# A graph network's sort on one core: one-hots from products of squared distances and Relu, in place of compares of spread rows

## The chip, the cores and the metric

The kernel runs on one core of a Trainium2 chip. The metric is the device time of one execution in microseconds (us). TensorE multiplies matrices, VectorE and ScalarE work on elements, GpSimd issues the scatters here, SyncE (SP) issues most of the DMAs.

## The reference

Four graph layers run over the same graph of 12,500 nodes and 412,500 edges, ordered by destination. Each gathers the features of the edges' sources, transforms them, and sums them by destination. Cut to what the sort serves:

```python
msg = jnp.einsum('emh,eh->em', A, h_src)              # layer 0, A chosen by edge type
m = jax.ops.segment_sum(msg, edge_dst, num_segments=n_nodes)
...
m = jnp.einsum('ei,eio->eo', feat[src], w)            # layer 1
neigh = jax.ops.segment_sum(m, dst, num_segments=num_nodes)
...
agg = jax.ops.segment_sum(msg * norm[:, None], dst, num_segments=num_nodes)   # layers 2 and 3
```

## The kernel before

Gathers and sums are done as matrix products with one-hot matrices. A first stage, `sort_pass`, makes these one-hots once and writes them to DRAM (`stream`, `tail`); all four layers read them back.

`sort_pass` takes the destinations in 98 blocks of 128 nodes, four blocks to a quad, 25 quads. For a quad, `one_quad` goes over the quad's edges in steps (175 in all): ScalarE makes keys (`make_keys`), VectorE compares them (`find`) and works out where each edge goes (`place`), TensorE counts (`count`), and GpSimd scatters the edges' records to DRAM (`rec`) by 20 indirect DMAs a step. A ring of eight places holds the steps on their way: keys for a further step wait until GpSimd has freed a place (`scattered`). When a quad's records have all been scattered, SP loads them block by block (`load_records`, into `recb`), the one-hots are built in `made`, and SP stores them (`store`).

A block has 40 tiles of 128 edges. Each tile needs three window one-hots of the source code (39 tiles times `SPREAD` = 3, and one more for the tile of self edges), one of the destination with edges in rows (`ST_SEL`) and its transpose (`ST_SELT`), all in 8-bit floats. Before the change, `turn` on TensorE spreads a tile's destinations and codes over all partitions (a product with the identity), ScalarE copies four tiles at a time from PSUM to SBUF (`take_rows`: 10 groups of destinations, 10 of codes), VectorE compares the spread rows with node numbers (line 932) and code numbers (lines 941 and 943), TensorE transposes the finished selects, and ScalarE copies these 10 groups to `made` (line 711). The 30 groups go through two PSUM buffers (`ps_rows`). `count_sources` and `split_sources` add a histogram on the way.

The order is fixed by the program of each engine. VectorE, ScalarE and TensorE each do the steps of quad n+1 and then the four blocks of quad n:

```python
with pe.Fori(0, QUADS - 1) as n:
    one_quad(n + 1)
    for q in range(Q):
        turn(n * Q + q, q & 1)
        count_sources(n * Q + q, q & 1)
```

SP does the attribute loads of quad n+1 (`load_attrs`) and then, in `move_blocks`, two record loads and, for each block of quad n, the store and the record load of the block two further on. The store waits until VectorE has finished the block (`built`) and ScalarE has taken all of its groups (`rows_taken`). `recb`, `made` and `code` have two places each. After the loop ScalarE, SP and VectorE fill the last steps of the ring with pads, and the last two blocks follow.

Of the kernel before, what the change touches and what calls it, by code (L numbers as in the profile page):

```python
# [17 lines left out]
F16, F8 = mybir.dt.float16, mybir.dt.float8e4  # L18
# [4 lines left out]
P = 128  # L23
# [447 lines left out]
def sort_pass(nc, m, e, attr, rec, stream, tail):  # L471

    with ExitStack() as ctx:
# [41 lines left out]
        ps_late_all = pb("ps_late", [P, 512])  # L515
        ps_late_sums = ps_late_all[:, 0:Q * (C + 1)].rearrange("p (q c) -> p q c", q=Q)
# [8 lines left out]
         dve_passed, pe_passed, act_passed, sel_t_made, codes_used, sources_taken, ends_made, ends_summed, hist_done) = (  # L525
# [4 lines left out]
                "act_passed", "sel_t_made", "codes_used", "sources_taken", "ends_made", "ends_summed", "hist_done"))  # L530
        landed = [m.dma_sem(f"sort_landed{k}") for k in range(2)]
        attr_in, rec_in, stored, wiped = (m.dma_sem(f"sort_{n}") for n in ("attr_in", "rec_in", "stored", "wiped"))
        LINKS = 14
        READY = 4 + 2 * C + Q
        ROW_GROUPS = NT // 4
        GROUPS_ALL = 3 * ROW_GROUPS
        THIRD = GROUPS // 3
# [26 lines left out]

        with nc.Block() as block:
            @block.sync
            def _(sp):
                rows = attr.rearrange("(t p) f -> p t f", p=P)

                def load_attrs(n):  # L570
                    i0, i1 = quad_range(sp, n)
                    t0 = first_tiles(sp, n)
                    with sp.Fori(i0, i1) as i:
                        sp.wait_ge(attr_in, i * (16 * Q))
                        sp.sem_inc(sp_passed, 1)
                        sp.wait_ge(scattered, i + 1)
                        sp.sem_inc(sp_passed, 1)
                        for q in range(Q):
                            sp.dma_start(ring[:, place_of(i), q, :, 0:D].squeeze(1),
                                         rows[:, tiles(t0[q] + local(i, i0) * C, C), :]).then_inc(attr_in, 16)  # L580

                def load_records(b, n, q):
# [6 lines left out]
                                 [bass.ds(n, 1), :, :, :].squeeze(0)).then_inc(rec_in, 16)  # L589

# [10 lines left out]
                def move_blocks(n, blocks):  # L601
# [5 lines left out]
                    for q in range(blocks):  # L607
                        store(n * Q + q, q & 1)
# [10 lines left out]
                with sp.Fori(i0, i1) as i:  # L619
# [4 lines left out]
                    for q in range(Q):  # L624
                        sp.dma_start(ring[:, place_of(i), q, :, 0:D].squeeze(1), rows[:, 0:C, :]).then_inc(attr_in, 16)
# [38 lines left out]
            def _(act):  # L664
# [30 lines left out]
                def take_rows(b, h):  # L695
                    for n in range(GROUPS_ALL):
                        at = 4 * (n % ROW_GROUPS)
                        act.wait_ge(rows_ready, b * GROUPS_ALL + n + 1)
                        if n < ROW_GROUPS:
                            if n == 0:  # L700
                                act.wait_ge(sel_t_made, b)
                            nc.scalar.copy(rows_dst[:, at:at + 4, 0:P], ps_rows[:, n & 1, :, :]).then_inc(rows_taken, 1)  # L702
                        elif n < 2 * ROW_GROUPS:
                            if n == ROW_GROUPS:
                                act.wait_ge(codes_used, b)
                            nc.scalar.copy(rows_code[:, at:at + 4, :], ps_rows[:, n & 1, :, :]).then_inc(rows_taken, 1)
                        else:
                            if n == 2 * ROW_GROUPS:
                                act.wait_ge(stored, b * 32 + 32)
                            act.sem_inc(act_passed, 1)  # L710
                            nc.scalar.copy(hots(h)[:, ST_SEL + at * P:ST_SEL + (at + 4) * P].rearrange("p (k n) -> p k n", n=P),
                                           ps_rows[:, n & 1, :, :], saturate=False).then_inc(rows_taken, 1)
# [11 lines left out]
            def _(pe):  # L724
# [30 lines left out]
                def turn(b, h):  # L755
                    pe.wait_ge(codes_made, b + 1)
                    for n in range(GROUPS_ALL):
                        pe.wait_ge(rows_taken, b * GROUPS_ALL + n + 1)
                        if n == 2 * ROW_GROUPS:
                            pe.wait_ge(sel_t_made, b + 1)  # L760
                        if n >= 2 * ROW_GROUPS:
                            pe.sem_inc(pe_passed, 1)
                        for k in range(4):
                            j = 4 * (n % ROW_GROUPS) + k
                            if n < 2 * ROW_GROUPS:
                                what = 1 - n // ROW_GROUPS
                                last = mm(ps_rows[:, n & 1, k, :], code[:, h, what, j:j + 1].to_broadcast([P, P]),  # L767
                                          m.ident_h[:, :], start=True, stop=True)
                            else:
                                last = mm(ps_rows[:, n & 1, k, :], hots(h)[:, ST_SELT + j * P:ST_SELT + (j + 1) * P],  # L770
                                          m.ident_b[:, :], start=True, stop=True)
# [8 lines left out]

                mm(hist, m.zeros[:, 0:P], m.zeros[:, 0:BLOCKS], start=True, stop=False, skip_group_check=True)
                pe.sem_inc(ends_summed, 2)
                one_quad(0)
# [12 lines left out]
            def _(dve):  # L796
# [12 lines left out]
                for q in range(Q):  # L809
                    v.tensor_scalar(key_bias[:, :, q], m.minus_first[:, 0:QUADS], 3.0 * NT, -float(q * P * NT), ALU.mult, ALU.add)\  # L810
                        .then_inc(ring_made, 1)
                dve.wait_ge(ring_made, READY)
# [99 lines left out]
                def build(b, h):  # L912
# [5 lines left out]
                    v.tensor_copy(code[:, h, 0, :], recb[:, h, :, D + 1:D + 2].squeeze(2))  # L918
                    v.tensor_scalar(code[:, h, 1, :], recb[:, h, :, D + 2:D + 3].squeeze(2), m.minus_first[:, bass.ds(b, 1)],  # L919
                                    None, ALU.add).then_inc(codes_made, 1)  # L920
# [6 lines left out]
                                    recb[:, h, :, D + 3:D + 4].to_broadcast([P, NT, TYPES]), ALU.is_equal, saturate=False)  # L927
                    dve.wait_ge(rows_taken, b * GROUPS_ALL + ROW_GROUPS + 2)
                    dve.sem_inc(dve_passed, 1)
                    sel_t = now[:, ST_SELT:ST_SELT + NT * P].rearrange("p (j n) -> p j n", n=P)  # L930
                    for js in (slice(0, NT - 1), slice(NT - 1, NT)):
                        last = v.tensor_scalar(sel_t[:, js, :], rows_dst[:, js, 0:P], m.node[:, 0:1], None, ALU.is_equal,
                                               saturate=False)
                    last.then_inc(sel_t_made, 1)
                    hot3 = now[:, 0:GROUPS * SPREAD * P].rearrange("p (j k n) -> p j k n", k=SPREAD, n=P)
                    for w in range(3):
                        js = slice(w * THIRD, (w + 1) * THIRD)
# [1523 lines left out]
```

## Time and profile before

| what | us |
|---|---|
| median of three runs (15356.47 to 15392.07) | 15357.72 |
| the profiled execution | 15369.46 |
| its span in the trace | 15367.7 |
| VectorE busy in it | 12428.4 |
| TensorE busy | 11675.6 |
| ScalarE busy | 7640.8 |
| GpSimd busy | 4796.6 |

The shares of busy time are means over many stages: the sort is the first third, and the engines' shares there are others than in the layers behind it. A line "L941" of the profile is line 941 of the kernel; PE is TensorE, PEld its weight loads, DVE VectorE, ACT ScalarE, POOL GpSimd, SPq the queue of SyncE. Behind a bar or in brackets stands the idle time of the engine just before the instruction, and what ended it.

### The profile page before, as it was taken

How to read it: one execution, taken by the hardware profiler on the slowest of the kernel's cores; microseconds unless marked ns; L12 is line 12 of the kernel's file. 1: busy time of each engine (PE TensorE's matmuls, PEld its weight loads, DVE VectorE, ACT ScalarE, POOL GpSimd, SP SyncE). 2: the span in 40 equal slices, each digit the busy share in tenths (PEclk: the TensorE clock that was granted, in tenths of full speed). 3: DMA queues.
4: the chain of work that ended last, by engine and by line, in shares of the span. 5: the costliest groups of instructions: out<-in, count | busy, mean ns of one | idle time of the engine just before them, and what ended most of it. 6: DMA issues, size and time to landing. Idle time of an engine off the chain costs nothing. (4 is left out here: it accounts for less than half of the span.)

```text
span 15367.7 us, 448340 instructions
## 1 busy us (share of the span) xinstructions
PE 11675.6 (76%) x153933; PEld 9020.5 (59%) x153934; DVE 12428.4 (81%) x20485; ACT 7640.8 (50%) x16914; POOL 4796.6 (31%) x4771
## 2 busy tenths in 40 slices
PE   1444444444444499789999979979969999999998
PEld 0233333333333366578888856656648888888886
DVE  4677777777777688778888878878869999999998
ACT  2333433334333366556666646656635555555554
POOL 1777777777777400011111100000001111111111
PEclk9555555555555599999999989999989999999998
DMA  8223333323333387622222258868853232322222
GB/s 229 74 85 89 92 92 92 89 85 92 92 92 92 111 228 228 189 100 110 105 104 107 108 167 235 236 193 235 235 123 86 83 85 85 85 82 82 83 82 68
DMA packets 1708076, 1893.32 MB, mean 123 GB/s; under 512 B 979785, under 2 KB 1415579, under 8 KB 1682683
## 3 DMA queue, kind: packets, MB, share of 16 engines
q1 hardware_dynamic: 1588957, 1851.74, 40.6%
q0 software_dynamic: 116864, 39.75, 1.6%
q14 instruction: 148, 1.21, 0.0%
q10 hardware_dynamic: 2078, 0.15, 0.0%
q8 instruction: 29, 0.48, 0.0%
HBM read 1443.55 MB, written 447.40 MB: 123 GB/s over the span
## 5 line engine op out<-in xcount | busy, mean ns | idle before, releaser
L655 POOL DMA_INDIRECT rec<-sort_ring,sort_idx x3520 | 3671.2, 1043 | 1523.3 <-issue 1404.6
L1299 DVE TENSOR_TENSOR e_full<-e_feats,e_masks 128x3840 bf16<-128x3840 bf16 x1179 | 2525.1, 2156 | 337.0 <-ACT e_feats L1257 275.8
L1212 PE MATMUL e_acc<-e_full,e_sel 128*128 128x384 bf16 (+1 forms) x11760 | 2120.0, 327 | 252.2 <-DVE e_full L1299 251.8
L1448 PE MATMUL e_acc<-e_outer,e_sel 128*128 128x272 f32 x7840 | 1897.4, 397 | 3.9 <-DVE e_outer L1543 3.9
L767 PE MATMUL sort_ps_rows<-ident_h,sort_code 128*128 128x128 f16 x7840 | 1067.3, 308 | 993.8 <-DVE sort_code L919 820.6
L1255 ACT CAST e_masks<-e_kind 128x1280 bf16<-128x1280 fp8e4 x1179 | 1482.6, 1258 | 614.1 <-DVE e_full L1299 565.4
L941 DVE TENSOR_SCALAR sort_made<-sort_rows_code,code_of 128x1664 fp8e4<-128x1664 f16 x882 | 1642.9, 1936 | 0.0
L1448 PEld LDWEIGHTS e_acc<-e_outer,e_sel 128*128 128x128 f32 x7840 | 1460.4, 190 | 281.5 <-issue 4.1
L1212 PEld LDWEIGHTS e_acc<-e_full,e_sel 128*128 128x128 fp8e4 x11760 | 1060.4, 97 | 913.8 <-issue 278.6
L767 PEld LDWEIGHTS sort_ps_rows<-ident_h,sort_code 128*128 128x128 f16 x7840 | 682.5, 132 | 1370.4 <-issue 756.0
L732 PE MATMUL sort_ps_count<-sort_hot,upper_b 128*128 x400 | 232.9, 582 | 1340.5 <-DVE sort_hot L824 1340.5
L1543 DVE TENSOR_TENSOR e_outer<-e_recb,e_feats 128x2720 f32<-128x2720 f32 x393 | 1173.2, 2985 | 0.5 <-issue 0.5
L1199 PEld LDWEIGHTS e_got<-own,e_hot 128*128 128x128 fp8e4 x34578 | 1034.9, 95 | 212.2 <-issue 98.8
L2018 ACT CAST sheaf_xt<-sheaf_ps_xt 102x512 bf16<-102x512 f32 x981 | 574.0, 585 | 1139.0 <-PE sheaf_ps_xt L2092 1121.6
L1199 PE MATMUL e_got<-own,e_hot 128*128 128x48 bf16 x34578 | 1063.5, 183 | 57.0 <-DMA e_hot<-stream 48.2
L702 ACT CAST sort_rows_dst<-sort_ps_rows 128x512 f16<-128x512 f32 x980 | 526.3, 586 | 1132.3 <-PE sort_ps_rows L767 1130.2
L2119 PE MATMUL sheaf_ps_v<-w3v,sheaf_hid 128*128 128x32 f32 x7840 | 1066.5, 281 | 0.6 <-ACT sheaf_hid L2023 0.6
L670 ACT ACTIVATE sort_keys<-key,sort_key_bias x800 | 173.0, 287 | 1758.6 <-POOLq L651 1360.6
L2119 PEld LDWEIGHTS sheaf_ps_v<-w3v,sheaf_hid 128*128 128x128 f32 x7840 | 983.5, 197 | 62.5 <-issue 6.5
L2143 PE MATMUL sheaf_by_src<-sheaf_msg,sheaf_hot_t 128*128 128x16 bf16 x33939 | 1007.6, 169 | 1.6 <-issue 1.6
L2143 PEld LDWEIGHTS sheaf_by_src<-sheaf_msg,sheaf_hot_t 128*128 128x128 bf16 x33939 | 971.8, 96 | 1.7 <-issue 1.7
L2023 ACT ACTIVATE sheaf_hid<-sheaf_ps_h,b 128x512 f32<-128x512 f32 x981 | 674.1, 687 | 534.1 <-PE sheaf_ps_h L2101 532.7
(451 smaller groups left out, 23058.4 us busy)
## 6 DMA issues: line engine op xcount, KB each, us to landing
e_hot<-stream SPq DMA_DIRECT2D x888, 480.0 KB, 3.9
stream<-sort_made SPq DMA_DIRECT2D x98, 2568.0 KB
e_sel<-stream SPq DMA_DIRECT2D x1176, 160.0 KB, 2.9
e_st<-stream SPq DMA_DIRECT2D x99, 1888.0 KB, 7.3
sheaf_gather<-stream SPq DMA_DIRECT2D x393, 384.0 KB, 3.1
e_hot<-stream SPq DMA_DIRECT2D x294, 448.0 KB, 3.6
tail<-sort_made SPq DMA_DIRECT2D x98, 660.0 KB
sheaf_by_dst<-tail SPq DMA_DIRECT2D x491, 128.0 KB, 3.0
```

The source lines that it names most:

```text
L655: nc.gpsimd.indirect_dma_start(out=rec[q], out_offset=bass.IndirectOffsetOnAxis(ap=idx[:, s, q, c:c + 1], axis=0), in_=ring[:, s, q, c, :] ...
L767: last = mm(ps_rows[:, n & 1, k, :], code[:, h, what, j:j + 1].to_broadcast([P, P]), m.ident_h[:, :], start=True, stop=True)
L941: v.tensor_scalar(hot3[:, js, k, :], rows_code[:, js, :], m.code_of[:, k:k + 1], None, ALU.is_equal, saturate=False)
L1199: last = mm(got[q & 1][:, n * 3 * D:(n + 1) * 3 * D], now[:, at * P:(at + 1) * P], rows, start=k == 0, stop=k == spread - 1)
L1212: last = mm(acc[h][:, 0:cols_all], now[:, n * P:(n + 1) * P], full[q & 1][:, n, :], start=j == 0, stop=j == NT - 1)
L1255: nc.scalar.copy(masks[q & 1][:, :, :, :], kinds.unsqueeze(3).to_broadcast([P, BATCH, TYPES, D]))
L1299: v.tensor_tensor(full[q & 1][:, :, 0:cols].rearrange("p j (t k f) -> p j t k f", t=TYPES, k=3), feats[q & 1][:, :, :, :].unsqueeze(2).to_ ...
L1448: last = mm(acc[h][:, 0:cols], sel[q & 1][:, n, :], outer[q & 1][:, n, :], start=j == 0, stop=j == NT - 1)
L1543: v.tensor_tensor(outer[q & 1][:, :, :].rearrange("p j (w f) -> p j w f", f=D), recb[h][:, js, 0:AW].unsqueeze(3).to_broadcast(shape), fea ...
L2023: nc.scalar.activation(hid[k][:, :], ps_h[:, :], ACT.Relu, bias=m.b1[:, 0:1]).then_inc(hid_ready, 1)
L2119: last = mm(ps_v[:, at:at + 2 * D], hid[s & 1][:, c * P:(c + 1) * P], m.w3v[:, :], start=False, stop=True, skip_group_check=True)
L2143: last = mm(src_sums((5 * j >> 1) + r), now_t[:, c, r * P:(r + 1) * P], parts[:, p, c, 1, :], start=False, stop=False, skip_group_check=True)
```

## The change

The one-hot of a number x at the place p is Relu(1 - (x - p)^2), since x and p are whole numbers. The change makes that square on TensorE, from a short product: x^2 in two parts (a 16-bit high part and the rest) and x are three rows of the moving operand, and 1, 1 and 2p (with signs) the weights; p^2 comes in as ScalarE's bias column. For the selects with edges in rows the roles are exchanged, and five rows hold the parts of p^2 too.

Per block, VectorE now makes only the three columns of each tile (`cols`: x, the high part of x^2, and the rest). TensorE transposes them (two products), ScalarE copies them from PSUM (`cols_t`), SP writes them to a DRAM buffer (`lines`) and, when that has landed, reads them back as rows (`rows`) in three partitions. Then TensorE and ScalarE go over 50 groups of up to four tiles: 30 for the three windows, 10 for the transposed selects and 10 for the selects; ScalarE's activation writes the one-hots straight to `made`. VectorE's compares of rows (lines 932, 941, 943), the buffers `rows_code` and `rows_dst`, and the waits between VectorE and the other two engines in the middle of a block are gone. The weights and bias columns are made once at the start of the stage. The `fields` of the edges become 16-bit integers.

```diff
@@ sort_pass, memory and names
-        code = sb("code", [P, 2, 2, NT], F16)
-        rows_code = sb("rows_code", [P, NT, P], F16)
-        rows_dst = sb("rows_dst", [P, NT, P + 2], F16)
+        cols = sb("cols", [P, 2, 2, 3, NT], F16)
+        square = sb("square", [P, 2, NT])
+        cols_t = sb("cols_t", [3 * NT, 2, P], F16)
+        rows = [sb(f"rows{h}", [5, NT, 2, P], F16) for h in range(2)]
+        window = sb("window", [5, SPREAD + 1, P], F16)
+        window_sel = sb("window_sel", [5, P], F16)
+        window_bias = sb("window_bias", [P, SPREAD + 1])
...
+        ps_cols = ps_late_all[0:3 * NT, P:3 * P].rearrange("p (w n) -> p w n", w=2)
...
-        GROUPS_ALL = 3 * ROW_GROUPS
-        THIRD = GROUPS // 3
+        SEL_T = SPREAD * ROW_GROUPS
+        SEL = SEL_T + ROW_GROUPS
+        GROUPS_ALL = SEL + ROW_GROUPS
+        MIDDLE = SPREAD * P // 2
...
+        def tiles_of(n):
+            w, first = n // ROW_GROUPS, 4 * (n % ROW_GROUPS)
+            return w, first, min(4, (GROUPS if 0 < w < SPREAD else NT) - first)
@@ SP
+                def lay_rows(b, h):
+                    sp.wait_ge(cols_taken, b + 1)
+                    sp.sem_inc(sp_passed, 1)
+                    sp.wait_ge(rows_ready, b * GROUPS_ALL + GROUPS_ALL)
+                    sp.sem_inc(sp_passed, 1)
+                    sp.dma_start(lines[h].rearrange("r j w n -> (r j) w n"), cols_t[:, :, :]).then_inc(lines_out, 16)
+                    sp.wait_ge(lines_out, b * 16 + 16)
+                    sp.sem_inc(sp_passed, 1)
+                    sp.dma_start(rows[h][0:3, :, :, :], lines[h]).then_inc(rows_in, 16)
...
                     for q in range(blocks):
+                        lay_rows(n * Q + q, q & 1)
                         store(n * Q + q, q & 1)
@@ ScalarE, take_rows (the loop over groups is new as a whole)
+                    act.wait_ge(cols_turned, b + 3)
+                    act.wait_ge(lines_out, b * 16)
+                    nc.scalar.copy(cols_t[:, :, :], ps_cols).then_inc(cols_taken, 1)
+                    act.wait_ge(stored, b * 32 + 32)
+                    act.sem_inc(act_passed, 1)
...
                     for n in range(GROUPS_ALL):
...
+                        w, first, count = tiles_of(n)
+                        act.wait_ge(rows_ready, b * GROUPS_ALL + (n + 1 + 2 * GROUPS_ALL))
+                        act.sem_inc(act_passed, 1)
+                        if n < SEL_T and first + count == NT:
+                            nc.scalar.activation(now[:, (HOTS - 1) * P:HOTS * P], ps_rows[:, n & 1, count - 1, :], ACT.Relu,
+                                                 bias=window_bias[:, w:w + 1], saturate=False)
+                            count -= 1
...
+                        if n < SEL:
+                            last = nc.scalar.activation(out, ps_rows[:, n & 1, 0:count, :], ACT.Relu,
+                                                        bias=window_bias[:, w:w + 1], saturate=False)
+                        else:
+                            last = nc.scalar.activation(out, ps_rows[:, n & 1, 0:count, :], ACT.Relu, saturate=False)
+                        last.then_inc(rows_taken, 1)
@@ TensorE, turn
                     pe.wait_ge(codes_made, b + 1)
+                    pe.wait_ge(cols_taken, b)
+                    for what in range(2):
+                        last = mm(ps_cols[:, what, :], cols[:, h, what, :, :].rearrange("p r j -> p (r j)"), m.ident_h[:, :],
+                                  start=True, stop=True, skip_group_check=True)
+                    last.then_inc(cols_turned, 1)
+                    pe.wait_ge(rows_in, b * 16 + 16)
+                    pe.sem_inc(pe_passed, 1)
                     for n in range(GROUPS_ALL):
+                        w, first, count = tiles_of(n)
+                        what = int(w >= SPREAD)
                         pe.wait_ge(rows_taken, b * GROUPS_ALL + n + 1)
...
+                        if n < SEL:
+                            last = mm(ps_rows[:, n & 1, 0:count, :], window[0:3, w, :], rows[h][0:3, first:first + count, what, :],
+                                      start=True, stop=True)
+                        else:
+                            for k in range(4):
+                                last = mm(ps_rows[:, n & 1, k, :], rows[h][:, first + k, 1, :], window_sel[:, :],
+                                          start=True, stop=True)
                         last.then_inc(rows_ready, 1)
@@ VectorE, at the start (some 25 small operations follow the two fills)
+                v.memset(rows[0][:, :, :, :], 1.0)
+                v.memset(rows[1][:, :, :, :], 1.0).then_inc(ring_made, 1)
...
@@ VectorE, build
+                    dve.wait_ge(cols_turned, b + 1)
+                    x = cols[:, h, :, 2, :]
+                    v.tensor_scalar(x[:, 0, :], recb[:, h, :, D + 1:D + 2].squeeze(2), -float(MIDDLE), None, ALU.add)
+                    v.tensor_scalar(x[:, 1, :], recb[:, h, :, D + 2:D + 3].squeeze(2), m.minus_first[:, bass.ds(b, 1)], -1.0,
+                                    ALU.add, ALU.max).then_inc(x_made, 1)
+                    dve.wait_ge(x_made, b + 1)
+                    v.tensor_tensor(cols[:, h, :, 0, :], x, x, ALU.mult)
+                    v.tensor_tensor(square[:, :, :], x, x, ALU.mult).then_inc(squares_made, 1)
+                    dve.wait_ge(squares_made, b + 1)
+                    v.tensor_tensor(cols[:, h, :, 1, :], square[:, :, :], cols[:, h, :, 0, :], ALU.subtract).then_inc(codes_made, 1)
...
-                    dve.wait_ge(rows_taken, b * GROUPS_ALL + ROW_GROUPS + 2)
...
-                        last = v.tensor_scalar(sel_t[:, js, :], rows_dst[:, js, 0:P], m.node[:, 0:1], None, ALU.is_equal,
-                                               saturate=False)
...
-                            v.tensor_scalar(hot3[:, js, k, :], rows_code[:, js, :], m.code_of[:, k:k + 1], None, ALU.is_equal,
-                                            saturate=False)
...
@@ the DRAM buffers
+    lines = [dram(f"lines{h}", (3, NT, 2, P), F16) for h in range(2)]
```

## Rows read from the trace of the kernel before

**Rows 1.** The page's busy share in 40 equal slices of the span, in tenths, GpSimd.
```profile
POOL 1777777777777400011111100000001111111111
```

**Rows 2.** Groups by line, 300 to 5250 us: busy, mean ns | idle before, releasers.
```profile
L655 POOL DMA_INDIRECT rec<-sort_ring,sort_idx x3520 | 3671.2, 1043 | 1523.3 <-issue 1404.6 <-DMA rec<-sort_ring,sort_idx 115.0 <-DMA sort_ring<-in_attr 3.0
```

**Rows 3.** Timeline of GpSimd, its first scatter: start, length, instruction, [idle before].
```profile
306.90 1.15 POOL L655 DMA_INDIRECT rec<-sort_ring,sort_idx  x1 [303.18 <-issue]
```

**Rows 4.** Waits, 1000 to 5000 us: who waited for whom, total us, times, longest.
```profile
ACT sort_keys L670 <- POOLq L651: 1117.6, 62, 26.9
```

**Rows 5.** Timeline of VectorE over one quad.
```profile
2510.73 0.17 DVE L915 COPY sort_sources<-src_hi 128x15 bf16 x1 [0.24 <-issue]
...
2541.24 0.18 DVE L915 COPY sort_sources<-src_hi 128x15 bf16 x1 [0.24 <-issue]
...
2579.66 1.06 DVE L845 TENSOR_TENSOR sort_before<-sort_ps_count,sort_base 128x400 f32<-128x400 f32 x2 [2.57 <-PE sort_ps_count L735]
...
2620.06 0.18 DVE L885 TENSOR_TENSOR sort_idx<-sort_whole,sort_over 128x20 f32 x1 [0.26 <-DVEq L884]
2640.27 0.99 DVE L824 TENSOR_TENSOR sort_hot<-sort_keys,sort_row 128x800 f32 x1 [20.04 <-ACT sort_keys L670]
```

**Rows 6.** Groups by line and shape, VectorE, 300 to 5250 us.
```profile
L941 DVE TENSOR_SCALAR sort_made<-sort_rows_code,code_of 128x1664 fp8e4<-128x1664 f16 x882 | 1642.9, 1936 | 0.0
```

**Rows 7.** Timeline of ScalarE: spread rows, finished selects, and the next quad's keys.
```profile
2516.01 1.07 ACT L702 CAST sort_rows_dst<-sort_ps_rows 128x512 f16<-128x512 f32 x2 [0.21 <-PE sort_ps_rows L767]
...
2528.10 1.07 ACT L711 CAST sort_made<-sort_ps_rows 128x512 fp8e4<-128x512 f32 x2 [0.36 <-PE sort_ps_rows L770]
...
2568.74 0.86 ACT L670 ACTIVATE sort_keys<-key,sort_key_bias  x4 [6.09 <-issue]
```

**Rows 8.** Groups by line and shape, ScalarE, the whole span.
```profile
L2023 ACT ACTIVATE sheaf_hid<-sheaf_ps_h,b 128x512 f32<-128x512 f32 x981 | 674.1, 687 | 534.1 <-PE sheaf_ps_h L2101 532.7
...
L711 ACT CAST sort_made<-sort_ps_rows 128x512 fp8e4<-128x512 f32 x980 | 526.5, 586 | 183.8 <-PE sort_ps_rows L770 183.8
```

**Rows 9.** Groups by line and shape, TensorE, 300 to 5250 us; 480 columns each.
```profile
L732 PE MATMUL sort_ps_count<-sort_hot,upper_b 128*128 x398 | 231.7, 582 | 1329.0 <-DVE sort_hot L824 1329.0
```

**Rows 10.** Timeline of SP's queue: stores, and the writes at the sort's end.
```profile
2511.08 0.34 SPq L598 DMA_DIRECT2D stream<-sort_made  x1
...
5236.14 0.33 SPq L598 DMA_DIRECT2D stream<-sort_made  x1
...
5238.32 5.51 SPq L632 DMA_DIRECT2D rec<-sort_zero_rec  x4
```

**Rows 11.** Stretches: length, busy of PE PEld DVE ACT POOL, PEclk, DMA share, GB/s.
```profile
2520.00:2522.00 2.00, 1.63 (x14) 0.96 (x13) 2.00 (x1) 1.79 (x4) 1.02 (x2) 0.50 0.93 298
2522.00:2524.00 2.00, 1.81 (x16) 1.17 (x14) 2.00 (x2) 1.58 (x4) 1.70 (x2) 0.50 0.14 29
...
5245.00:5246.00 1.00, 0.00 (x0) 0.00 (x0) 0.00 (x0) 0.00 (x0) 0.00 (x0) 0.50 0.21 23
```

**Rows 12.** DMA issues of the whole span: count, KB each, median us to landing.
```profile
e_extra<-spill SPq DMA_DIRECT2D x294, 68.0 KB, 2.7
```

**Rows 13.** The four writes of sort_zero_rec, 10.5 KB each, behind the last store.
```profile
DMA to landing us min/median/max: 3.3/5.1/7.2
```

**Rows 14.** Timeline of VectorE: a fill of the set-up, first codes, last compare.
```profile
286.74 2.86 DVE L800 MEMSET sort_ring<- 128x3360 f32 x1 [0.65 <-issue]
...
500.57 0.26 DVE L919 TENSOR_SCALAR sort_code<-sort_recb,minus_first 128x40 f16<-128x40 f32 x1
...
5235.59 0.28 DVE L943 TENSOR_SCALAR sort_made<-sort_rows_code,code_of 128x128 fp8e4<-128x128 f16 x1
```

**Rows 15.** Timeline of VectorE and GpSimd side by side, at a block's start.
```profile
5175.75 3.75 DVE L908 TENSOR_TENSOR own<-sort_sources,iota 128x1470 fp8e4<-128x1470 bf16 x2
...
5175.92 2.35 POOL L655 DMA_INDIRECT rec<-sort_ring,sort_idx  x1 [0.30 <-issue]
...
5182.90 5.41 DVE L932 TENSOR_SCALAR sort_made<-sort_rows_dst,node 128x4992 fp8e4<-128x4992 f16 x1 [2.89 <-ACT sort_rows_dst L702]
5183.19 0.97 POOL L655 DMA_INDIRECT rec<-sort_ring,sort_idx  x1 [0.30 <-issue]
```

More of the change, by code:

```diff
@@ L468, in _, with sort_pass @@
                 v.memset(m.ones_b[:, :], 1.0)
-def sort_pass(nc, m, e, attr, rec, stream, tail):
+def sort_pass(nc, m, e, attr, rec, lines, stream, tail):
     with ExitStack() as ctx:
@@ L567, in _ @@
             def _(sp):
-                rows = attr.rearrange("(t p) f -> p t f", p=P)
+                edges = attr.rearrange("(t p) f -> p t f", p=P)
                 def load_attrs(n):
@@ L624, in _ @@
                     for q in range(Q):
-                        sp.dma_start(ring[:, place_of(i), q, :, 0:D].squeeze(1), rows[:, 0:C, :]).then_inc(attr_in, 16)
+                        sp.dma_start(ring[:, place_of(i), q, :, 0:D].squeeze(1), edges[:, 0:C, :]).then_inc(attr_in, 16)
                 move_blocks(QUADS - 1, BLOCKS - (QUADS - 1) * Q)
@@ new lines, in take_rows @@
+                    act.wait_ge(cols_turned, b + 3)
[3 more added lines that the diff above has]
+                    act.sem_inc(act_passed, 1)
+                    now = hots(h)
+                    by_window = now[:, 0:GROUPS * SPREAD * P].rearrange("p (j k n) -> p j k n", k=SPREAD, n=P)
+                    for n in range(GROUPS_ALL):
+                        w, first, count = tiles_of(n)
[5 more added lines that the diff above has]
+                            count -= 1
+                        if n < SEL_T:
+                            out = by_window[:, first:first + count, w, :]
+                        else:
+                            at = (ST_SELT if n < SEL else ST_SEL) + first * P
+                            out = now[:, at:at + 4 * P].rearrange("p (k n) -> p k n", n=P)
+                        if n < SEL:
[4 more added lines that the diff above has]
+                        last.then_inc(rows_taken, 1)
@@ L811, in _, with link @@
                         .then_inc(ring_made, 1)
+                v.memset(rows[0][:, :, :, :], 1.0)
+                v.memset(rows[1][:, :, :, :], 1.0).then_inc(ring_made, 1)
+                laid = [0]
+                def link(ins):
+                    laid[0] += 1
+                    ins.then_inc(line_made, 1)
+                    dve.wait_ge(line_made, laid[0])
+                starts = [1.0 - MIDDLE + w * P for w in range(SPREAD)] + [0.0]
+                for w, start in enumerate(starts):
+                    v.tensor_scalar(line_at[:, w:w + 1], m.ident[0:5, 2:3], 2.0 * start, None, ALU.mult)
+                    link(v.tensor_scalar(window_bias[:, w:w + 1], m.node[:, 0:1], start, None, ALU.add))
```

92 lines of the change are left out of this document (38 added, 54 removed).

## The prediction, made before the result was known

> **What bounds the kernel now.** I first read the page's busy shares by slice [rows 1]: GpSimd is busy at seven tenths from the second to the thirteenth of forty slices, and hardly later. This is the sort stage; what comes after it is untouched by the change. In the sort GpSimd issues 3520 scatters, 3671.2 us busy and 1523.3 us idle, 303.2 of these before the first [rows 2, 3]: 4891 us, or 1.39 us each. Hardly any of the idle time ends on another engine: 115 us on the scatters' own landing, the rest is GpSimd's own issue. A step has 20 scatters (27.9 us), a quad of four blocks has 7 steps, so GpSimd needs 195.6 us per quad, and a quad lasts that long. The list of waits agrees: between 1000 and 5000 us ScalarE waits 1117.6 us for GpSimd's sequencer [rows 4]. In VectorE's timeline of one quad [rows 5] a block takes 30.5 us from one sources copy to the next (2510.73, 2541.24), the seven steps of another quad run at 7 us each, then comes a wait of 20 us for keys, that is for a free place in the ring. So VectorE, ScalarE and TensorE together have about 20 us of slack per quad, and no more. Work taken off VectorE alone is off the path; work added to the chain that runs through ScalarE and TensorE is free up to 20 us per quad, 5 us per block.
>
> **What is removed.** Per block VectorE loses nine compares of 1.936 us [rows 6], one of 5.41 [rows 15] and two small ones of 0.3: 23.4 us of its 30.5. It keeps about 7 us and can run up to two blocks ahead. By itself this is worth nothing while GpSimd is the bound.
>
> **What is added, ScalarE and TensorE.** Both have 30 groups per block now; the change makes them 50 (30 of windows, 10 transposed selects, 10 selects), through the same two PSUM buffers. The pace is a loop: copy, wake, products, wake. Two copies take 1.07 us and the idle time before the next two is 0.21, so a pair of groups takes 1.28 us; where each group also counts up a semaphore on both engines, the idle time is 0.36 and a pair takes 1.43 [rows 7]. The new ScalarE part counts, the new TensorE part doesn't: half of the 0.15 us, 0.07. An activation with a bias column takes 0.687 us where the copy of the same size takes 0.586 [rows 8]: 0.10 more in each pair with a bias. One product of 512 columns I hold equal to the four of 128: 480 columns take 582 ns [rows 9], so 512 take 0.61 at the half clock that the stage is granted [rows 11], and the pair's 1.28 less a copy leaves 0.74 for four products and two wakes. So a pair takes 1.28 + 0.07 + 0.10 = 1.46 us for the 20 pairs with a bias and 1.36 for the other five; with 0.3 for the last tile, which is split off, a block's groups take 29.2 + 6.8 + 0.3 = 36.3 us. Bounds: 25 x 1.285 + 0.3 = 32.4, and 25 x (1.43 + 0.10) + 0.3 = 38.6. I take 36.3, since both additions have a row.
>
> **What is added, the round trip.** Before a block's first group, its codes are transposed, copied, written to DRAM and read back by SP. SP comes to that only after it has issued the store of the block before, and that store waits for the last group of that block. So nothing of the round trip lies beside groups: it is a gap of ScalarE and TensorE. I count from the end of the last group. SP issues the store 0.6 us later (VectorE's compares end 0.24 before 2510.73, the issue is at 2511.08; rows 5, 10), then the record load, then the write of the lines at about 2.8. The same queue now holds 3.2 MB of store and 0.4 of records: the DMA engines are full to 2522, 10.9 us behind the store's issue, and for the last store, which has no record load behind it, from 5236.14 to little past 5245, 9.4 us [rows 10, 11]. Does a small write wait behind these? The end of the sort shows it: four writes of 10.5 KB are issued from 5238.3 on; the longest takes 7.2 us, the shortest 3.3 [rows 13], and 5238.3 + 7.2 is the moment at which the store has drained. So: 0.6 + 10.9 + 1.0 for the write itself + 0.5 for SP + 3.0 for the load back + 0.8 for the first group's product with its two wakes = 16.8 us, and 15.3 where no record load lies between (the last block of a quad). Without queueing, the write issued at 2.8 and landed 2.7 later, the gap would be 2.8 + 2.7 + 0.5 + 3.0 + 0.8 = 9.8 us. I take the queue, by rows 13.
>
> The load back brings three rows of 20,480 bytes to three partitions, which no row of before resembles. 2.7 us, a load of 68 KB over many partitions [rows 12], is its low end, twice that the high one; I take 3.0, near the low end, as the bytes are no more. The Trainium skill ("DMA: Bandwidth & Descriptors", Why a DMA increments its semaphore by 16 and not by 1) says that such a DMA runs only on as many engines as divide its outer size, here three; by that page's 27 GiB/s per engine and 2 us of fixed cost I would estimate 2.7 us, which moves the sum by 0.3 x 98 blocks, 30 us down.
>
> **The step part of a quad.** The next quad's steps lie on the same chain, since all engines take them in program order between two quads' blocks. From ScalarE's last group: 6.1 us of register loads and 0.9 of keys [rows 7] (hidden today behind VectorE's compares, exposed now), 4.9 to the first placing, 47.7 for seven steps (from 2579.66 to the sixth index at 2620.24, plus 7.05; rows 5), 1.7 to the squares, 0.5 for two transposes, 0.5 for their copy, 0.5 for SP, 2.7 for the write with an empty queue, 0.5, 3.0 for the load, 0.8: 69.8 us to the next block's first group. SP's attribute and record loads meanwhile lie under it.
>
> **Sum.** A quad: 69.8 + 4 x 36.3 + 16.8 + 16.8 + 15.3 = 263.9 us. GpSimd's 195.6 fits inside and is no longer the bound. Set-up adds 15 us: two fills of 5120 words at 0.85 ns (the fill of 3360 takes 2.86 us, rows 14) and some 25 small linked operations at 0.25. The first codes come at 500.8 today [rows 14], so the first group starts at about 524; 145.2 + 48.9 end the first quad at 718, 23 quads x 263.9 = 6070 end at 6788; 32 us of pads and record loads, two blocks of 36.3 and 15.3 between them end at 6908. Today the last compare ends at 5235.9 [rows 14], and the same follows on it. That is 1672 us more: 15,369 of the profiled execution becomes 17,041, and less the 12 us by which that lies above the median, 17,030 us, 11% slower.
>
> Ends: pairs at 1.285, no queueing, a load of 2.7 and a step part of 68 make a quad of 68 + 129.6 + 3 x 9.5 = 226.1 and 16,110 us. Pairs at 1.53, a load of 5.4 and a step part of 72.2 make 72.2 + 154.4 + 19.2 + 19.2 + 17.7 = 282.7 and 17,490 us.
>
> **Rivals.** (1) The write of the lines isn't held behind the store: gaps of 9.8, a quad of 244.4, 16,560 us. For it: it is small. Against it: rows 13. (2) Round trip and pairs at their dear ends: 17,490 us. (3) GpSimd stays the bound, not slower: a quad must stay under 195.6, so a block with its gap under (195.6 - 69.8) / 4 = 31.5 us; there it decides. Then only set-up and a longer tail come on top, 25 us: 15,380, no change. Against it: ScalarE's bare 0.535 us per group (two in 1.07, rows 7) fills 26.8 of the 31.5 and leaves under 5 us for two DMAs one after the other, each 2.7 [rows 12]. (4) The compares hold GpSimd up now, and without them it is quicker: scatters take 1043 ns in the mean and 0.97 us undisturbed, 0.073 x 3520 = 257 us, and 15,120 us if (3) holds too. Against it: a scatter takes 2.35 us beside VectorE's sources compare, which stays, but 0.97 beside a compare that goes [rows 2, 15]. The Trainium skill ("GPSIMD Engine Reference", Specifications) says that GpSimd shares its SBUF interfaces with VectorE, in contention where VectorE has two SBUF inputs or a 2-port mode; the trace agrees: the sources compare has two inputs, the removed ones have one.
>
> **How the numbers follow.** The forecast as summed: 0.70. Rival 1: 0.16. Rival 2: 0.09. Rival 3: 0.03. Rival 4: 0.01, something else 0.01. The range goes from the low end to the high end, 16,110 to 17,490, and leaves out rivals 3 and 4. A measurement of this kernel tells some 0.3% from no change. Faster 0.01, same 0.03, slower 0.96.
>
> **What would show it.** ScalarE's groups in the sort should come in pairs of 1.36 to 1.46 us, with gaps of about 16 us between blocks, ended by TensorE, which itself waited for the DMA of the rows. The write of the lines should land some 9 us after its issue inside a quad and in under 3 us for a quad's first block. GpSimd should wait some 68 us per quad for indices or attributes, and the sort should end near 6910. VectorE's busy time should fall by 98 x 23.4 = 2290 us. I am wrong if GpSimd still issues without a break, or if the write of the lines passes the store.

## The result and the profile after

The changed kernel takes 17,160.96 us (median, 17,125.61 to 17,182.9), the kernel before 15,357.09 in the runs beside it: a ratio of 1.117, interval 1.1159 to 1.1188. The forecast was 17,030 with a range from 16,110 to 17,490.

| what | before | after |
|---|---|---|
| the profiled execution, us | 15369.46 | 17205.88 |
| end of the sort (VectorE's last addition to `deg`), us from the span's start | 5237.3 | 7007.2 |
| from there to the end, us | 10,130 | 10,197 |
| VectorE busy, us | 12428.4 | 10298.7 |
| ScalarE busy, us | 7640.8 | 9181.6 |
| GpSimd busy, us | 4796.6 | 4786.3 |

Of the 1836 us between the two profiled executions the sort takes 1770. The other 67 lie in work that the change doesn't touch; they are no part of what follows.

The page of the changed kernel: busy time and share of the engines, then GpSimd's busy share in 40 slices.

```profile
PE 13021.1 (76%) x150209; PEld 8776.1 (51%) x150210; DVE 10298.7 (60%) x19630; ACT 9181.6 (53%) x19070; POOL 4786.3 (28%) x4771
...
POOL 1646455464554645000111111000000111111111
```

Against [rows 1] GpSimd's even seven tenths have become four to six: it waits now. For what, its group says (300 to 7100 us, grouped by line and shape; the counterpart of [rows 2]):

```profile
L683 POOL DMA_INDIRECT rec<-sort_ring,sort_idx x3520 | 3666.5, 1042 | 3263.7 <-DMA sort_ring<-in_attr 1683.9 <-issue 1470.9 <-DMA rec<-sort_ring,sort_idx 108.9
```

As many scatters, as long each, but 1740 us more of idle time. Nearly all of it ends on a load of attributes: SP issues the loads for the next quad only behind the last store of this one, so this wait is the mark of a quad that ends late on the other engines. The list of waits, 400 to 7010 us (who waited for whom: total us, times, longest), shows what these engines wait for in turn:

```profile
DVE sort_hot L897 <- ACT sort_keys L698: 2331.8, 51, 97.1
POOL rec L683 <- DMA sort_ring<-in_attr: 1683.9, 41, 75.9
...
PE sort_ps_rows L806 <- DMA sort_rows<-lines: 1277.8, 98, 16.9
```

TensorE waits 98 times, once per block, for the rows to come back from DRAM, 13 us each. ScalarE's wait for GpSimd's sequencer, 1117.6 us in [rows 4], is down to 149.2 us in the whole sort. ScalarE's timeline over one quad shows both terms of the sum, the groups and the gaps (start, length, instruction, count, idle time before):

```profile
2946.69 1.27 ACT L745 ACTIVATE sort_made<-sort_ps_rows,sort_window_bias 128x512 fp8e4<-128x512 f32 x2 [6.53 <-PE sort_ps_rows L806]
...
2981.97 1.09 ACT L748 ACTIVATE sort_made<-sort_ps_rows 128x512 fp8e4<-128x512 f32 x2 [0.29 <-PE sort_ps_rows L810]
2984.02 0.37 ACT L726 CAST sort_cols_t<-sort_ps_late 120x256 f16<-120x256 f32 x1 [0.96 <-PE sort_ps_late L796]
3001.30 1.26 ACT L745 ACTIVATE sort_made<-sort_ps_rows,sort_window_bias 128x512 fp8e4<-128x512 f32 x2 [16.91 <-PE sort_ps_rows L806]
3002.77 1.26 ACT L745 ACTIVATE sort_made<-sort_ps_rows,sort_window_bias 128x512 fp8e4<-128x512 f32 x2 [0.21 <-PE sort_ps_rows L806]
...
3036.28 1.18 ACT L748 ACTIVATE sort_made<-sort_ps_rows 128x512 fp8e4<-128x512 f32 x2 [0.20 <-PE sort_ps_rows L810]
...
3055.03 1.26 ACT L745 ACTIVATE sort_made<-sort_ps_rows,sort_window_bias 128x512 fp8e4<-128x512 f32 x2 [16.24 <-PE sort_ps_rows L806]
...
3090.02 1.18 ACT L748 ACTIVATE sort_made<-sort_ps_rows 128x512 fp8e4<-128x512 f32 x2 [0.20 <-PE sort_ps_rows L810]
...
3106.24 1.26 ACT L745 ACTIVATE sort_made<-sort_ps_rows,sort_window_bias 128x512 fp8e4<-128x512 f32 x2 [13.71 <-PE sort_ps_rows L806]
...
3141.51 1.18 ACT L748 ACTIVATE sort_made<-sort_ps_rows 128x512 fp8e4<-128x512 f32 x2 [0.20 <-PE sort_ps_rows L810]
3152.45 0.87 ACT L698 ACTIVATE sort_keys<-key,sort_key_bias  x4 [9.77 <-issue]
...
3207.79 0.37 ACT L726 CAST sort_cols_t<-sort_ps_late 120x256 f16<-120x256 f32 x1 [38.63 <-PE sort_ps_late L796]
3215.13 1.26 ACT L745 ACTIVATE sort_made<-sort_ps_rows,sort_window_bias 128x512 fp8e4<-128x512 f32 x2 [6.97 <-PE sort_ps_rows L806]
```

Read from the end of a last group to the start of the next first one. Groups of the second block: 3001.30 to 3037.46, 36.2 us, in pairs of 1.47. Gaps: 2983.06 to 3001.30, 18.2; 3037.46 to 3055.03, 17.6; 3091.20 to 3106.24, 15.0. Step part: 3142.69 to 3215.13, 72.4. From 2946.69 to 3215.13 a quad lasts 268.4 us; the mean over 23 quads is 267.8 (the first blocks' copies of columns lie at 529.31 and 6688.78).

SP's timeline of the same quad shows what is in a gap:

```profile
2940.41 0.39 SPq L613 DMA_DIRECT2D lines<-sort_cols_t  x1
2942.09 0.25 SPq L616 DMA_DIRECT2D sort_rows<-lines  x1
2983.45 0.38 SPq L625 DMA_DIRECT2D stream<-sort_made  x1
2984.01 0.37 SPq L626 DMA_DIRECT2D tail<-sort_made  x1
2984.70 0.82 SPq L604 DMA_DIRECT2D sort_recb<-rec  x1
2985.79 1.07 SPq L613 DMA_DIRECT2D lines<-sort_cols_t  x1
2995.99 0.25 SPq L616 DMA_DIRECT2D sort_rows<-lines  x1
...
3092.77 0.91 SPq L613 DMA_DIRECT2D lines<-sort_cols_t  x1
3101.16 0.26 SPq L616 DMA_DIRECT2D sort_rows<-lines  x1
```

The read can be issued only when the write of the lines has landed. With nothing ahead of it on the queue that takes 1.7 us (2940.41 to 2942.09). Behind a store and a record load it takes 10.2 (2985.79 to 2995.99), behind a store alone 8.4. The same 60 KB thus wait some 7 to 8.5 us for what stands in front of them: 3.2 MB of store, and in two of the three gaps 0.4 MB of records.

### The profile page after: what moved, and what is told of

Same layout as the page of the kernel before. It is cut to its first block and busy times, and to the rows that moved or that the text cites. A ratio compares the mean times of both kernels' runs of the same rounds, so it can differ in the third digit from the quotient of the medians.

```text
span 17204.1 us, 449273 instructions
## 1 busy us (share of the span) xinstructions
PE 13021.1 (76%) x150209; PEld 8776.1 (51%) x150210; DVE 10298.7 (60%) x19630; ACT 9181.6 (53%) x19070; POOL 4786.3 (28%) x4771
## 5 line engine op out<-in xcount | busy, mean ns | idle before, releaser
L683 POOL DMA_INDIRECT rec<-sort_ring,sort_idx x3520 | 3666.5, 1042 | 3263.7 <-DMA sort_ring<-in_attr 1683.9
L806 PE MATMUL sort_ps_rows<-sort_rows,sort_window 3*128 3x512 f16 x3920 | 2274.3, 598 | 1869.4 <-DMA sort_rows<-lines 1277.8
L745 ACT ACTIVATE sort_made<-sort_ps_rows,sort_window_bias 128x512 fp8e4<-128x512 f32 x3920 | 2497.5, 677 | 1663.2 <-PE sort_ps_rows L806 1619.7
L806 PEld LDWEIGHTS sort_ps_rows<-sort_rows,sort_window 3*128 3x128 f16 x3920 | 388.1, 99 | 3724.7 <-ACT sort_made L745 2426.6
L897 DVE TENSOR_TENSOR sort_hot<-sort_keys,sort_row 128x800 f32 x200 | 198.4, 992 | 2444.4 <-ACT sort_keys L698 2341.6
L2358 DVE TENSOR_SCALAR sheaf_hot_t<-sheaf_codes,sheaf_code 128x384 bf16<-128x384 f16 x3829 | 935.4, 316 | 0.0
```

Source lines behind the costliest of these rows:

```text
L683: nc.gpsimd.indirect_dma_start(out=rec[q], out_offset=bass.IndirectOffsetOnAxis(ap=idx[:, s, q, c:c + 1], axis=0), in_=ring[:, s, q, c, :] ...
L745: last = nc.scalar.activation(out, ps_rows[:, n & 1, 0:count, :], ACT.Relu, bias=window_bias[:, w:w + 1], saturate=False)
L806: last = mm(ps_rows[:, n & 1, 0:count, :], window[0:3, w, :], rows[h][0:3, first:first + count, what, :], start=True, stop=True)
L2358: last = v.tensor_scalar(hot_t[SET[q]][:, c, :], codes[:, :], code[q][:, c:c + 1], None, ALU.is_equal)
```

## The experiments

All sort ends below are the times of VectorE's addition to `deg`; after has 7007.2, before 5237.3.

**1. The small write ahead of the store.** SP lays the rows of block b+1 before it stores block b.

```diff
+                    lay_rows(n * Q, 0)
                     for q in range(blocks):
-                        lay_rows(n * Q + q, q & 1)
+                        if q + 1 < blocks:
+                            lay_rows(n * Q + q + 1, (q + 1) & 1)
                         store(n * Q + q, q & 1)
```

> The changed kernel, but SP lays out the rows of block b+1 before it stores block b. Theory (the gap between blocks is the write of the lines held behind the store): a gap falls from 18.2, 17.6 and 15.0 us to what a quad's first block shows from its columns' copy on, 1.3 + 7.0 = 8.3 us, for 73 gaps: 17,161 - 630 = 16,530 us. Rival (the round trip costs this by itself, whatever is queued ahead): gaps and time stay, 17,160 us.

Measured: 16,480.37 us, 1.073 of before (1.0704 to 1.076); the sort ends at 6374.1, 633 us earlier. SP's timeline, and ScalarE's at the same gap:

```profile
2992.12 0.32 SPq L613 DMA_DIRECT2D lines<-sort_cols_t  x1
2993.93 0.23 SPq L616 DMA_DIRECT2D sort_rows<-lines  x1
2994.78 0.38 SPq L625 DMA_DIRECT2D stream<-sort_made  x1
```

```profile
2989.46 1.09 ACT L750 ACTIVATE sort_made<-sort_ps_rows 128x512 fp8e4<-128x512 f32 x2 [0.29 <-PE sort_ps_rows L812]
2991.51 0.37 ACT L728 CAST sort_cols_t<-sort_ps_late 120x256 f16<-120x256 f32 x1 [0.96 <-PE sort_ps_late L798]
2998.88 1.26 ACT L747 ACTIVATE sort_made<-sort_ps_rows,sort_window_bias 128x512 fp8e4<-128x512 f32 x2 [7.00 <-PE sort_ps_rows L808]
```

The write lands in 1.8 us, the gap shrinks from 18.2 to 8.3, and the three gaps of a quad together by 26 us; the sort has 73 gaps, and 26 x 73 / 3 = 633. The store and the record load ahead of the write were half of the gaps: 26 of 50.8 us, from 9.9 of 18.2 down to 6.9 of 15.0. Whether the write would also have passed them on another engine's queue was not tried.

**2. The rest of the gap too.** Besides edit 1, TensorE transposes the columns of block b+1, and ScalarE copies them, at group 30 of block b.

```diff
+                        if n == AHEAD and not last_one:
+                            turn_cols(b + 1, 1 - h)
...
+                        if n == AHEAD and not last_one:
+                            take_cols(b + 1)
```

> As the run before, and the columns of block b+1 are also transposed and copied in the middle of block b's groups (at group 30), so that the round trip lies beside groups. Theory (round trip is serial with the groups): a gap shrinks to the source count and the first product, about 3 us with the interruption, 73 x 13.6 us less than the changed kernel: 16,170 us. Rival (the columns of the next block come late, since its records load behind the store): the waits move into the middle of the block and the time stays near 16,530 us.

Measured: 16,007.25 us, 1.043 of before (1.040 to 1.0458); the sort ends at 5874.9, 1132 us earlier than after, 140 more than expected. ScalarE's timeline, the copy inside the block and the next block's start:

```profile
2991.65 0.37 ACT L729 CAST sort_cols_t<-sort_ps_late 120x256 f16<-120x256 f32 x1
...
3005.83 0.60 ACT L757 ACTIVATE sort_made<-sort_ps_rows 128x512 fp8e4<-128x512 f32 x1 [0.27 <-PE sort_ps_rows L825]
3007.71 1.26 ACT L754 ACTIVATE sort_made<-sort_ps_rows,sort_window_bias 128x512 fp8e4<-128x512 f32 x2 [1.28 <-PE sort_ps_rows L821]
```

Of the gap 1.3 us are left (3006.43 to 3007.71), where 3 were expected. A quad is 221 us (first writes of lines at 2963.26 and 3184.55), still over GpSimd's 195.6.

**3. Three PSUM buffers, in the changed kernel otherwise as it is.** To make room, the histogram of sources moves into the bank of `ps_late` and isn't kept right there: here and in experiments 4 and 5 the source counts are lost.

```diff
-        ps_rows = pb("ps_rows", [P, 2, 4, P])
+        ps_rows = pb("ps_rows", [P, 3, 4, P])
...
-                        pe.wait_ge(rows_taken, b * GROUPS_ALL + n + 1)
+                        pe.wait_ge(rows_taken, b * GROUPS_ALL + (n if n >= 2 else n + 1))
```

> The changed kernel with three PSUM buffers for the groups in place of two (the histogram moves into another bank). Theory (a pair's 1.47 us is the loop of activation, wake, product, wake over two buffers): the groups go at ScalarE's own pace, 0.59 us, and a block's 50 take 29.7 us in place of 36.2: 17,161 - 98 x 6.5 = 16,520 us. Rival (ScalarE or TensorE is itself at its limit in a pair): 17,160 us.

Measured: 16,358.39 us, 1.065 of before (1.0615 to 1.0678); the sort ends at 6224.5, 783 us earlier, which is 8.0 per block. ScalarE's timeline of one block:

```profile
2986.30 5.31 ACT L744 ACTIVATE sort_made<-sort_ps_rows,sort_window_bias 128x512 fp8e4<-128x512 f32 x9 [16.39 <-PE sort_ps_rows L805]
...
3009.16 5.20 ACT L747 ACTIVATE sort_made<-sort_ps_rows 128x512 fp8e4<-128x512 f32 x10
```

No idle time is left between the groups: 3014.36 - 2986.30 = 28.1 us in place of 36.2, or 0.56 us a group where 0.59 was expected. So the pace of the groups was the loop through two buffers (copy, wake, product, wake), as the prediction had it, and not ScalarE's work.

**4. Experiments 2 and 3 together.**

> Both at once. Theory: the two savings add up, a quad of 72.5 + 4 x 29.7 + 3 x 3.3 = 201 us, still above GpSimd's 195.6: 15,530 us, some 1% above the kernel before. Rival (GpSimd or SP takes over earlier): above 15,700 us.

Measured: 15,493.93 us, 1.009 of before (1.0063 to 1.0115); the sort ends at 5356.4. SP's first writes of two quads, the list of waits (1000 to 5000 us), and GpSimd's group:

```profile
2914.72 0.40 SPq L613 DMA_DIRECT2D lines<-sort_cols_t  x1
...
3110.45 0.39 SPq L613 DMA_DIRECT2D lines<-sort_cols_t  x1
```

```profile
ACT sort_keys L700 <- POOLq L681: 837.2, 44, 27.9
```

```profile
L685 POOL DMA_INDIRECT rec<-sort_ring,sort_idx x3520 | 3668.8, 1042 | 1640.1 <-issue 1437.6 <-DMA rec<-sort_ring,sort_idx 199.5 <-DMA sort_ring<-in_attr 3.1
```

A quad is 195.7 us, GpSimd's 195.6; ScalarE waits for a place in the ring again, as in [rows 4], and the waits for attributes are gone. A block with its gap takes 29.5 us here (2968.76 to 2998.29, the writes of two blocks), under the 31.5 from which rival 3 was said to decide. The rival was a real case; the change as made was 18 us per block away from it (267.8 less 195.6, over four blocks).

**5. Less still: experiment 4 without 20 of the 50 groups** (windows 2 and 3 are not made).

> Three buffers and the early columns, with the 20 groups of the second and third window left out (their one-hots are zeros, filled once). Theory (GpSimd's scatters are the floor): ScalarE's and TensorE's quad falls to 72.5 + 4 x 18 + 10 = 155 us, under GpSimd's 195.6, which is the bound again: 15,357 + 27 set-up + 12 fill - 20 at the tail = 15,375 us. Rival (no floor at GpSimd): 98 x 11.7 us below the run with 50 groups, about 14,400 us.

Measured: 15,423.96 us, 1.006 of before (1.0045 to 1.008); sort end 5311.3.

```profile
L687 POOL DMA_INDIRECT rec<-sort_ring,sort_idx x3520 | 3655.8, 1039 | 1630.2 <-issue 1439.5 <-DMA rec<-sort_ring,sort_idx 184.6 <-DMA sort_ring<-in_attr 6.1
```

Taking 40% of the groups out of experiment 4 moves the sort's end by 45 us in all, and a quad still lasts 195.4 us (two quads from SP's write at 2713.92 to that at 3104.70). GpSimd's scatters are the floor: shorter blocks no longer shorten a quad.

**6. The load back, half of it.** The changed kernel reads only the first half of each row back (the rest of the one-hots is made from old rows).

```diff
-                    sp.dma_start(rows[h][0:3, :, :, :], lines[h]).then_inc(rows_in, 16)
+                    sp.dma_start(rows[h][0:3, 0:NT // 2, :, :], lines[h][:, 0:NT // 2, :, :]).then_inc(rows_in, 16)
```

> The changed kernel, but only half of each block's rows (10,240 of 20,480 bytes per partition) is read back; the other tiles' one-hots are left out (they come from stale rows). Theory (the load back takes over a microsecond more than I had put because 60 KB go to three partitions): it lands 1.1 us sooner, 98 x 1.1 = 110 us: 17,050 us. Rival (its time is a fixed cost): 17,160 us.

Measured: 16,996.64 us, 1.109 of before (1.1071 to 1.1114); sort end 6884.8, 122 us earlier, 1.25 per block. SP's issue of a load back and ScalarE's first group behind it:

```profile
3002.14 0.25 SPq L616 DMA_DIRECT2D sort_rows<-lines  x1
```

```profile
3005.78 1.26 ACT L745 ACTIVATE sort_made<-sort_ps_rows,sort_window_bias 128x512 fp8e4<-128x512 f32 x2 [15.13 <-PE sort_ps_rows L806]
```

3.6 us in place of 5.0 to 5.3: bytes count in this load, not only its fixed time.

**7. The kernel before without its nine window compares** (the window one-hots stay zero).

```diff
-                        for k in range(SPREAD):
-                            v.tensor_scalar(hot3[:, js, k, :], rows_code[:, js, :], m.code_of[:, k:k + 1], None, ALU.is_equal,
-                                            saturate=False)
```

> The kernel before without the nine window compares of a block; the windows are filled with zeros once, so the one-hots of the sources are left out. Theory (VectorE's compares lie beside GpSimd's scatters): only the last two blocks get shorter, 2 x 17.4 us less, 12 us of fill more: 15,335 us, no change that can be told. Rival (the compares hold GpSimd up, or VectorE is the bound): from 15,100 us down to 15,357 - 98 x 17.4 = 13,650 us.

Measured: 15,369.14 us, 1.002 of before (1.0011 to 1.0033).

```profile
L655 POOL DMA_INDIRECT rec<-sort_ring,sort_idx x3520 | 3646.7, 1036 | 1601.1 <-issue 1392.8 <-DMA rec<-sort_ring,sort_idx 202.7 <-DMA sort_ring<-in_attr 5.5
```

What the change takes away is worth nothing by itself: 1643 us of VectorE's busy time [rows 6] are gone, and no time is won. The sort even ends 31 us later (5268.7); 14 of these lie in front of the first scatter (321.1 against the 306.90 of [rows 3]), where this kernel fills `made` with zeros once. The scatters' mean falls by 7 ns only (1043 to 1036), which is what is left of rival 4; in experiment 4, where all of VectorE's compares of rows are gone, it is 1042.

**8. The kernel before with its nine window compares done twice**, the first time into a buffer that nobody reads (`fields` in 16-bit integers makes room for it).

```diff
+        twin = sb("twin", [P, GROUPS, SPREAD, P], F8)
...
                         for k in range(SPREAD):
+                            v.tensor_scalar(twin[:, js, k, :], rows_code[:, js, :], m.code_of[:, k:k + 1], None, ALU.is_equal,
+                                            saturate=False)
+                        for k in range(SPREAD):
                             v.tensor_scalar(hot3[:, js, k, :], rows_code[:, js, :], m.code_of[:, k:k + 1], None, ALU.is_equal,
```

> The kernel before, with each of the nine window compares of a block done twice, the first time into a buffer of its own that nobody reads (the edges' fields are 16-bit integers here as in the changed kernel, which makes room for it). VectorE gets 9 x 1.936 = 17.4 us more per block, 69.7 per quad. Theory (VectorE, ScalarE and TensorE together have 20 us of slack per quad under GpSimd, and no more): the first 20 us are free, 49.7 us x 24.5 quads = 1217 us come on top: 16,585. Rival a (the extra work is hidden under GpSimd as a whole): 15,390. Rival b (no slack, the chain of the blocks already sets the end): 69.7 x 24.5 = 1708 on top, 17,065.

Measured: 16,558.05 us, 1.078 of before (1.0759 to 1.0802). VectorE's timeline at a block's compares, and the list of waits, 1000 to 6000 us:

```profile
2514.15 5.65 DVE L942 TENSOR_SCALAR sort_twin<-sort_rows_code,code_of 128x1664 fp8e4<-128x1664 f16 x3
2519.71 5.64 DVE L945 TENSOR_SCALAR sort_made<-sort_rows_code,code_of 128x1664 fp8e4<-128x1664 f16 x3
```

```profile
POOL rec L656 <- issue: 1946.2, 2789, 54.6
...
PE sort_ps_rows L768 <- DVE sort_code L920: 1670.5, 82, 26.4
```

GpSimd now stands idle for up to 54.6 us at a time, and TensorE waits for VectorE's codes in 82 blocks: VectorE sets the pace. The run takes 1204 us more, 49.1 per quad. The added work is less than the 69.7 that was put: three compares start 5.56 us before the next three, less than 3 x 1.936, since each starts before the one ahead of it has ended; so nine are 16.7 us and a quad's are 66.7. So some 18 us of a quad were free. [Rows 5] show a wait of 20.04 in one quad; the same wait in twelve quads of the kernel before is 15.1 to 21.3, in the mean 18.2. The slack was read nearly rightly, 2 us too high, and the rest of the added work came on top; other amounts of work were not tried.

## Why the prediction was right, and where it missed

**What bounds the kernel.** Right, and shown from both sides: 1643 us less work on VectorE bring nothing (experiment 7), of 66.7 us more per quad some 18 are free (experiment 8), and a kernel with short enough blocks falls back to 195.7 us per quad (experiment 4).

**The groups.** 36.2 us per block against 36.3. Pairs with a bias come every 1.473 us (put at 1.46), those without every 1.38 (1.36). The groups of the changed kernel by line and shape, 300 to 7100 us, on ScalarE and TensorE:

```profile
L745 ACT ACTIVATE sort_made<-sort_ps_rows,sort_window_bias 128x512 fp8e4<-128x512 f32 x3626 | 2345.5, 685 | 1663.2 <-PE sort_ps_rows L806 1619.7 <-issue 8.0
L748 ACT ACTIVATE sort_made<-sort_ps_rows 128x512 fp8e4<-128x512 f32 x980 | 566.1, 597 | 115.3 <-PE sort_ps_rows L810 115.3
```

```profile
L806 PE MATMUL sort_ps_rows<-sort_rows,sort_window 3*128 3x512 f16 x3724 | 2179.8, 604 | 1859.9 <-DMA sort_rows<-lines 1277.8 <-ACT sort_made L745 494.6
```

685 ns with the bias, as the 687 of [rows 8]; 604 ns for a product of 512 columns, as the 0.61 scaled from [rows 9].

**The queue.** Right. The write was put behind the store's drain, against rival 1; it lands 10.2 and 9.7 us after its issue, 8.4 with no record load between, and 1.7 in an empty queue. Experiment 1 takes it out of the queue and wins 633 us. Rival 1 gave 16,560 for a write that is held by nothing; experiment 1, in which it goes ahead, takes 16,480.

**The load back: the term that was mis-sized.** It was put at 3.0 us, between 2.7 and 5.4. From its issue to the first group it takes 4.6 to 5.3 us in this quad, 5.0 in the mean; less the 0.8 for the product and its wakes, that is 4.2. Up to the issue of the load, the three gaps take 12.9, 12.6 and 10.0 us from the last group's end, where 13.0, 13.0 and 11.5 were put; so the surplus of the first two gaps (18.2 and 17.6 against 16.8) is this load; in the third it is hidden by a store that drained 1.5 us sooner than put. The choice of the low end, "as the bytes are no more" than those of [rows 12], was the mistake: there 68 KB go to many partitions, here 60 KB to three, and half the bytes are 1.25 us less (experiment 6). The Trainium skill ("DMA: Bandwidth & Descriptors", Why a DMA increments its semaphore by 16 and not by 1) has a load with an outer size of three run on three engines; no run here shows on how many it ran. By its 27 GiB/s per engine I would estimate that the 10,240 bytes that each engine is spared are worth 0.35 us; the run shows 1.25, and the measurement decides. That few partitions are the reason was not tried with another layout.

**The step part.** 72.4 us against 69.8. Its register loads take 9.77 us where [rows 7] show 6.09 (why they are longer was not tried), and the load back 1.2 more; the write in the empty queue with SP's wake takes 1.7 us where 2.7 + 0.5 was put. The rest is 0.8 less in all.

**The set-up.** 26.6 us against 15: the first compare of the steps starts at 322.51, against 295.90 before. VectorE's timeline:

```profile
290.40 0.43 DVE L853 TENSOR_SCALAR sort_key_bias<-minus_first 128x25 f32<-128x25 f32 x4
292.88 8.59 DVE L855 MEMSET sort_rows<- 5x10240 f16 x1 [2.05 <-issue]
303.55 8.59 DVE L856 MEMSET sort_rows<- 5x10240 f16 x1 [2.08 <-issue]
312.07 0.08 DVE L866 TENSOR_SCALAR sort_line_at<-ident 5x1 f32<-5x1 f32 x1
...
322.51 0.99 DVE L897 TENSOR_TENSOR sort_hot<-sort_keys,sort_row 128x800 f32 x1 [2.90 <-ACT sort_keys L698]
```

The step that failed: "two fills of 5120 words". They are fills of 10,240 elements of 2 bytes, and start 10.67 us apart, 1.04 ns per element; the row itself shows 8.59 of that, and the rest stands as idle time before it. The fill of 3360 4-byte elements in [rows 14] has the same price if its 0.65 us of idle time is counted in: 3.51 us, 1.04 ns per element. So both the count and the 0.85 ns were too low. The Trainium skill ("VectorE: DVE Perf Modes", Zero memsets can be issued as uint32 (trn2)) states that a fill takes one cycle per element whatever the type, and that a fill of zeros can be issued by words. The trace agrees on the first (these are fills with one); by it and the 0.96 GHz given there I would estimate a set-up of 27.6 us: 21.3 for the fills and the 6.3 put for the small operations.

**The sum.** A quad is 267.8 us against 263.9, 23 quads 90 us; the set-up adds 12. That a quad is off by so little is in part luck: the load back (4 x 1.2 us) and the register loads (3.7) cost 8.5 more than put, and nearly half of that is made up by terms put too high, 1.5 for the write in the empty queue, 0.8 in the rest of the step part and 1.5 for the drain in the third gap. Quads and set-up are 102 together, where the sort's end moved by 1770 against the 1672 forecast, 98 more. The forecast is 131 us (0.8%) below the median; the other 33 lie outside the sort, and executions of the changed kernel differ by more than that (17,125.61 to 17,182.9).

**VectorE and GpSimd.** GpSimd waits 1683.9 us for attributes, 69 per quad; 68 were forecast. VectorE's busy time falls by 2130 us, not 2290: the rows that go add up to 2230 where instructions overlap (the nine compares 1642.9 in all, not 882 x 1.936 = 1708, [rows 6]), and against them stand five small column operations in place of two (60 us) and the set-up (25). Neither is on the path.

**The rivals.** Rival 2 had 17,490 from dear ends of all terms; of these only the load went in that direction, and the step part, whose register loads took it to 72.4 where the dear end had 72.2. Rival 3's mechanism holds in experiment 4, where the round trip lies beside the groups and no longer has to fit into the 5 us that were held against it, but not its price: there the sort ends 119 us after that of the kernel before, of which 27 are set-up and 85 GpSimd's longer waits for its own scatters (199.5 against 115.0), a term that the prediction had not. Rival 4 is refuted by experiments 7 and 4: without the compares a scatter takes 1036 and 1042 ns, not 970.

## What to carry to other kernels

Before work is moved from one engine to two others, read which engine sets the period and how much slack the others have per period: here 1643 us off the unloaded engine were worth nothing by themselves (experiment 7), and the loaded chain, which had some 18 us of slack per quad, got 90 more (267.8 less the 195.6 - 18 that it took before). A small round trip through DRAM in front of a block costs what stands ahead of it on the queue; put it ahead of the big store, and a period ahead of its use, before counting what the engines gain. Two buffers between two engines make a loop of both durations and two wakes; a third one gave 8 us per block here, a fifth of a block's 36.2.

## What was not expected of the hardware

**GpSimd's wait for its own scatters tends to be longer the shorter the sort is, and without VectorE's window compares.** With the nine window compares its wait for the landing of `rec` is 69.3 us in experiment 8 (sort end 6421.0) and 115.0 before (5237.3). Without them it is 108.9 in the changed kernel (7007.2), 157.9 to 168.8 in experiments 1 to 3, 199.5 and 184.6 in experiments 4 and 5, and 202.7 in experiment 7 (5268.7). Experiment 7 loses 88 us to it, against 25 that its shorter scatters give back. What makes the landings late was not taken apart.

**A load into three partitions.** 60 KB in 4.2 us, of which half the bytes are 1.25 to 1.5 us, beside 2.7 us for 68 KB over many partitions [rows 12].

No version that was run beats the kernel before. Of those that compute everything, experiment 2 comes nearest, at 1.043.
